# A fused graph network on one core: the relation stage loads and compares a chunk's types in two parts, and its gathers run one chunk further ahead of its scatters

**Profiler page.** One profiled execution on the slowest core, in us unless ns is written; L12 is line 12 of the kernel. 1 busy time (PEld: TensorE's weight loads), 2 busy tenths in 40 slices (PEclk: granted clock), 3 DMA queues, 4 the chain that ended last, 5 costly groups with the idle time before them and its releaser, 6 DMA issues. The chain is left out here.

```text
span 4979.0 us, 30430 instructions
## 1 busy us (share of the span) xinstructions
PE 2353.3 (47%) x8870; PEld 1415.7 (28%) x8870; DVE 2972.3 (60%) x3595; ACT 933.8 (19%) x1345; POOL 3530.3 (71%) x3150
## 2 busy tenths in 40 slices
PE   7810156665577760000433222167663756656563
PEld 3400033343344440000433222022221433333332
DVE  8865166665677765566532222066664778778784
ACT  0011011211344431111000000044442111111110
POOL 8877676663777717777488888777774577777774
PEclk9955555555799985555555555588886777777776
DMA  1044243432344432222122222345442011110100
GB/s 27 10 123 134 35 89 88 87 84 68 100 143 144 146 125 64 63 77 64 12 5 5 5 5 5 46 141 156 153 148 63 19 31 27 25 31 21 31 25 11
DMA packets 347736, 327.80 MB, mean 66 GB/s; under 512 B 223248, under 2 KB 295835, under 8 KB 346365
## 3 DMA queue, kind: packets, MB, share of 16 engines
q1 hardware_dynamic: 84368, 236.67, 13.3%
q0 software_dynamic: 144256, 45.62, 10.4%
q10 hardware_dynamic: 118944, 43.56, 3.6%
HBM read 170.38 MB, written 156.58 MB: 66 GB/s over the span
## 5 line engine op out<-in xcount | busy, mean ns | idle before, releaser
L1352 POOL DMA_INDIRECT sum_table<-e_add_rows,e_add_idx x392 | 657.1, 1676 | 173.8 <-issue 118.0
L1704 POOL DMA_INDIRECT out_x<-g_out_rows,end_index x392 | 401.2, 1023 | 224.0 <-issue 122.2
L533 POOL DMA_INDIRECT d_ring<-g_table,pos x392 | 392.9, 1002 | 217.9 <-issue 124.2
L533 POOL DMA_INDIRECT c_ring<-x_table,pos x392 | 396.3, 1011 | 204.1 <-issue 121.9
L533 POOL DMA_INDIRECT g_ring<-x_table,pos x392 | 418.8, 1068 | 172.2 <-issue 119.1
L533 POOL DMA_INDIRECT b_ring<-h_table,src x392 | 404.9, 1033 | 180.0 <-issue 116.0
L343 POOL DMA_INDIRECT x_dst<-in_x,dst x392 | 436.2, 1113 | 133.5 <-issue 133.5
L533 POOL DMA_INDIRECT f_ring<-con_table,pos x392 | 419.3, 1070 | 133.7 <-issue 126.8
L1880 PE MATMUL g_pX<-w,g_h_T 128*128 128x512 f32 x784 | 442.7, 716 | 114.9 <-DVEq L1740 114.8
L1617 PE MATMUL f_pH<-f_T,w2in 128*128 128x448 f32 x672 | 316.8, 617 | 277.8 <-DVE f_T L1509 277.8
L1399 PE MATMUL e_pS<-e_values,e_equal 128*128 128x17 f32 x784 | 168.8, 374 | 418.9 <-DVEq L1372 418.9
(11 more groups left out here) (342 smaller groups left out, 5250.4 us busy)
## 6 DMA issues: line engine op xcount, KB each, us to landing
f_sums<-sum_table ACTq DMA_DIRECT2D x126, 238.0 KB
sum_table<-c_zero SPq DMA_DIRECT2D x39, 715.0 KB, 5.3
g_table<-c_g SPq DMA_DIRECT2D x42, 448.0 KB, 2.5
g_etype<-in_etype_rows SPq DMA_DIRECT2D x14, 1204.0 KB
h_table<-a_xp SPq DMA_DIRECT2D x28, 560.0 KB, 3.2
a_x<-in_x SPq DMA_DIRECT2D x28, 448.0 KB, 5.0
b_h_node<-h_table ACTq DMA_DIRECT2D x28, 448.0 KB, 4.6
b_x_node<-in_x SPq DMA_DIRECT2D x28, 448.0 KB, 3.5
```

The source lines that it names most:

```text
L533: pool.indirect_dma_start(out=ring[:, t, :], out_offset=None, in_=table, in_offset=bass.IndirectOffsetOnAxis(ap=idx[:, c * C + t:c * C + t ...
L1352: pool.indirect_dma_start(out=g.sums[b], out_offset=bass.IndirectOffsetOnAxis(ap=aidx[:, c % 2, t:t + 1], axis=0), in_=add[:, c % 2, t, :] ...
L1704: pool.indirect_dma_start(out=g.out, out_offset=bass.IndirectOffsetOnAxis(ap=g.endI[:, n:n + 1], axis=0), in_=out[:, c % 2, t, :], in_offs ...
```

**Old kernel.**

| | before |
| --- | --- |
| median of 3 runs | 4964.66 us (4962.52 to 4970.22) |
| the profiled execution, its own time | 4980.69 us |
| span of its profile | 4979.0 us |
| relation stage in the span | from about 3808 us to the end |
| VectorE busy over the span | 2972.3 us (60%) |
| GpSimd busy over the span | 3530.3 us (71%) |
| TensorE matmuls busy over the span | 2353.3 us (47%) |

**Reference program.**

```python
x = h[src]
y = h[dst]
c = w_comp[etype]
xb = jnp.einsum('ei,bio->ebo', x, weight)
msg = jnp.einsum('eb,ebo->eo', c, xb)
x_hat = x @ A1_w.T + A1_b
y_hat = y @ A2_w.T + A2_b + rel_emb[etype]
a = jnp.tanh(jax.nn.relu(jnp.sum(x_hat * y_hat, axis=-1) / scale))
...
nei = jax.ops.segment_sum(a[:, None] * msg, dst, num_segments=N)
...
curr = h[src[last_e]] @ self_loop_weight
h_new = jnp.where((in_deg > 0)[:, None], nei + curr, jnp.zeros_like(nei))
return jax.nn.relu(h_new)
```

**Patch.** Three things are changed. The types are loaded in two parts, of 16 and of 12 columns, each as soon as the quads that read its place in the chunk before have been multiplied (four quads, then seven). They are compared in two parts, the first where the whole was compared, the second at the end of `messages`; TensorE waits for the second only ahead of quad 4. And GpSimd's order becomes gather 0, 1, 2, 3, scatter 0, gather 4, scatter 1, and so on, with scatters 11, 12 and 13 at the end.

```diff
+QE = 4
...
+        parts = (slice(0, 4 * QE * P), slice(4 * QE * P, C * P))
...
+        type_here = [S("type_here0"), S("type_here1")]
...
             for c in range(EC):
-                if c:
-                    sp.wait_ge(rel_done, c * Q)
-                sp.dma_start(etype[:], g.etype_rows[c * CE:(c + 1) * CE].partition_broadcast(NREL)).then_inc(type_here, 16)
+                for i, to in enumerate(parts):
+                    if c:
+                        sp.wait_ge(rel_done, (c - 1) * Q + (QE, Q)[i])
+                    sp.dma_start(etype[:, to], g.etype_rows[c * CE + to.start:c * CE + to.stop].partition_broadcast(NREL)
+                                 ).then_inc(type_here[i], 16)
...
                 gather_rows(pool, g.T3, ring[:, c % 2], g.posI, c, rows[c % 2])
-                if c > 1:
-                    scatter(c - 2)
-            scatter(EC - 2)
-            scatter(EC - 1)
+                if c > 2:
+                    scatter(c - 3)
+            for c in range(EC - 3, EC):
+                scatter(c)
...
-            def one_hot(c):
-                dve.wait_ge(type_here, c * 16 + 16)
-                nc.vector.tensor_scalar(onehot, etype[:], g.relid[:, 0:1], None, ALU.is_equal).then_inc(hot_ready, 1)
+            def one_hot(c, i):
+                to = parts[i]
+                dve.wait_ge(type_here[i], c * 16 + 16)
+                nc.vector.tensor_scalar(onehot[:, to], etype[:, to], g.relid[:, 0:1], None, ALU.is_equal).then_inc(hot_ready, 1)
...
                 if c + 1 < EC:
-                    one_hot(c + 1)
+                    one_hot(c + 1, 0)
                 dve.wait_ge(squashed, c + 1)
...
                 dve.drain().then_inc(cr.owned, 1)
+                if c + 1 < EC:
+                    one_hot(c + 1, 1)
...
-            one_hot(0)
+            one_hot(0, 0)
+            one_hot(0, 1)
...
-                pe.wait_ge(hot_ready, c + 1)
+                pe.wait_ge(hot_ready, 2 * c + 1)
...
                 for q in range(2, Q):
+                    if q == QE:
+                        pe.wait_ge(hot_ready, 2 * c + 2)
                     relation(c, q)
```

More of the change, by code:

```diff
@@ L1682, in stage_relations @@
         rows, scattered = [SW("rows0"), SW("rows1")], [SW("scattered0"), SW("scattered1")]
-        (ring_free, type_here, h_ready, hot_ready, turned, turned_sb, rel_done, rel_sb, bases_done, bases_used,
+        type_here = [S("type_here0"), S("type_here1")]
+        (ring_free, h_ready, hot_ready, turned, turned_sb, rel_done, rel_sb, bases_done, bases_used,
          scored, squashed, masked, out_ready) = (S(x) for x in (
-             "ring_free", "type_here", "h_ready", "hot_ready", "turned", "turned_sb", "rel_done", "rel_sb",
+             "ring_free", "h_ready", "hot_ready", "turned", "turned_sb", "rel_done", "rel_sb",
              "bases_done", "bases_used", "scored", "squashed", "masked", "out_ready"))
```

**After the run.** The edit saved 1.6% of the run time.

| | before | after |
| --- | --- | --- |
| median time | 4967.44 us (4962.52 to 4973.55, 4 runs) | 4889.19 us (4877.32 to 4891.27, 4 runs) |
| ratio, 95% interval | | 0.9837 (0.9817 to 0.9857) |
| span of the profiled execution | 4979.0 us | 4875.6 us |
| first gather of the relation stage | 3807.32 us | 3789.46 us |
| relation stage, first gather to end | 1171.7 us | 1086.1 us |

The change makes the kernel 78 us faster. So stages are compared here from their own first gather to the end of the span, one trace for each kernel: 85.6 us less, which lies inside the interval of the times (71 to 91 us).

A forecast was written before the change was run, and what follows sets the result against it. The prediction took GpSimd to bound the relation stage: 3808 + 1061 = 4869 us, with 9 us of landing 4878 against 4979, 101 us less; a few us off for short waits left 93, so 4872 us, range 4852 to 4912.

The forecast's parts named there:

- VectorE's chunk would fall from 78.5 to about 65 us: Relation stage: with the types loaded in two parts VectorE's waits are nearly gone, its chunk falling from 78.5 to about 65 us.
- GpSimd would then pace the stage: Relation stage: once VectorE's waits are nearly gone, GpSimd's indirect DMAs set the pace at 75.8 us a chunk.
- A gap-free GpSimd needs the order as well: Ends of the relation stage: a fourth early gather and three scatters kept for the end let GpSimd work without a gap.
- The better pace alone would give 13 x 2.7 = 35 us, and the reordering the rest: Relation stage: GpSimd's pace taken alone gives 35 us; reordering fills the early hole and keeps three scatters for the end.
- The sum of GpSimd's work, 1061 us: Relation stage: 784 indirect DMAs, 418.8 + 401.2 us busy and 119.1 + 122.2 us of issue, run without a gap from 3808 us.
- The landing after the last of them: End of the span: 9 us of landing, from 46 us after the last finished rows, of which last scatters take about 37.
- the 101 us of the bare sum: Whole span: GpSimd's gap-free work plus landing ends at 4878 us against 4979, 101 us less.
- short waits left over: Relation stage: a few us taken off the 101 us gain for remaining short waits, which leaves 93 us.
- The way to a slower kernel that the prediction named: Relation stage: GpSimd's DMAs stretch, pace stays at 78 us, a late scatter adds 36 us, about 5000 us; slower: chance 0.03.
- a scatter left over at the end: End of the relation stage: in the slower case, a scatter moved behind the last gather adds its 36 us.

**Why the prediction was right, and the terms that were off.**

The time was forecast to fall by 93 us, to 4872 us (4852 to 4912), and fell by 78 us, to 4889.19 us. The main cause of the 78 us is that the wait for the edge types left VectorE's chain while GpSimd, the next limit, was kept full from the first gather to the last scatter. VectorE's wait for types fell from 180.7 to 27.0 us and GpSimd's wait for finished rows from 101.8 us to none. That wait is what came back: in the relation stage, from its first gather to its end, 101.8 us of it went, GpSimd's own work grew by 14 us and the landing at the end by 2 us, and the stage became 86 us shorter. Each half does less alone: with only the loads split the kernel took 4923.82 us against 4972.96 for the kernel before, run along with it (ratio 0.9912), and with only the new order 4968.9 us (0.9994, interval 0.9980 to 1.0008).

- **VectorE's chunk would fall from 78.5 to about 65 us.** Right: 65.5 us where gathered rows are ready, and 65 to 66 us through the whole stage when half of the scatters were left out.
- **GpSimd would then pace the stage.** Right. The late chunks are 77 us apart and VectorE waits 12 us in each for gathered rows; with half of the scatters left out the stage was 96 us shorter.
- **A gap-free GpSimd needs the order as well.** Right. With only the loads split, and the old order of gathers and scatters, GpSimd stood 22.0 us before scatter 0 and 14.5 + 3.7 us in the last two scatters, and the stage was 34 us longer (1120 against 1086 us).
- **The better pace alone would give 13 x 2.7 = 35 us, and the reordering the rest.** Wrong in its shares. GpSimd's pace in the middle of the stage fell by less than 1 us a chunk (78.3 to 77.6 us with the loads split alone) and not by 2.7, and still the split alone gave 51 us of the stage, because faster VectorE work also shortens GpSimd's holes at both ends, from 90 to 40 us. The forecast of the whole change did not suffer from it: it was added up from GpSimd's work and not from these shares.
- **The sum of GpSimd's work, 1061 us.** Here the prediction was too low. The same 784 indirect DMAs took 410.9 + 425.8 us busy and 119.1 + 119.5 us of issue, 1075 us, 14 us more than before. The landing after the last of them took 10.8 us (4864.8 to 4875.6 us) and not 9. These two terms, 16 us, are the difference between the 101 us of the bare sum and the 85.6 us measured. The forecast took 8 us off the 101 for short waits left over, which brought it nearer to the result for the wrong reason: GpSimd had no such waits left.
- **The way to a slower kernel that the prediction named: GpSimd's DMAs stretch beside denser VectorE work, and the pace stays at 78 us.** Half of its mechanism was there. The pace in the late chunks is about 77 us, not 75.8. Its other half, a scatter left over at the end, did not come: the last finished rows were ready at 4807 us and GpSimd reached them without a wait.

Where do the 14 us come from? GpSimd's busy time rose by 16.7 us and its gaps of issue fell by 2.7 us. An indirect DMA mostly takes 0.94 us (gather) or 0.98 us (scatter) on GpSimd. Those that took over 0.2 us more are 64 of the 784 before and 93 in the changed kernel, up to 2.8 us long; what all 784 took above the usual time adds up to 66 us before and 82 us after, which is the whole rise. The long ones stand beside certain VectorE operations. The timeline of the changed kernel, twice:

```profile
4226.26 1.62 POOL L534 DMA_INDIRECT g_ring<-x_table,pos  x1 [0.30 <-issue]
4226.48 1.28 DVE L1736 TENSOR_SCALAR g_etype<-g_etype,relid 86x2048 f32<-86x2048 int32 x1
...
4227.93 1.09 DVE L1766 TENSOR_TENSOR g_message<-g_message,norm_bank 128x896 f32<-128x896 f32 x1
4228.18 0.94 POOL L534 DMA_INDIRECT g_ring<-x_table,pos  x1 [0.30 <-issue]
...
4229.09 1.69 DVE L1768 TENSOR_TENSOR g_message<-g_message,g_rel 128x896 f32<-128x896 f32 x1
...
4229.43 2.18 POOL L534 DMA_INDIRECT g_ring<-x_table,pos  x1 [0.30 <-issue]
...
4230.85 2.02 DVE L1771 TENSOR_TENSOR_SCAN g_running<-g_mask,g_message 128x896 f32<-128x896 f32 x1
...
4231.91 2.22 POOL L534 DMA_INDIRECT g_ring<-x_table,pos  x1 [0.30 <-issue]
4232.99 1.02 DVE L1736 TENSOR_SCALAR g_etype<-g_etype,relid 86x1536 f32<-86x1536 int32 x1
```

```profile
4246.86 1.83 DVE L848 TENSOR_TENSOR g_out_rows<-g_out_rows,g_running 128x896 f32<-128x896 f32 x1
4246.92 2.60 POOL L534 DMA_INDIRECT g_ring<-x_table,pos  x1 [0.30 <-issue]
```

In the relation stage of the changed kernel all 28 compares of types (L1736) have a long DMA beside them, and so has each of the 14 executions of L1417, L1768, L1771, L848 and L1782, which all read two full tiles of SBUF. Beside the 14 executions of L1766 and the 28 of L138, which read one tile of SBUF and one of PSUM (`norm_bank`), no DMA is long. The ends tie them together too: an indirect DMA that starts within L1768 or L848 ends 0.8 to 0.9 us after it, however early it began (4231.61 us after an end at 4230.78, 4249.52 after one at 4248.69). VectorE executes the same operations in both kernels, except that 14 compares became 28 shorter ones. Before, 13 executions of these lines (two of them compares) fell into GpSimd's idle time; now none can. What the DMAs took above their usual time goes against GpSimd's wait for finished rows in all six traces: 60 us with 180.2 us of wait (half of the scatters left out), 61 with 105.9 (the new order alone), 66 with 101.8 (before), 79 with 40.2 (the split alone), and 82 and 86 with none (the changed kernel, and the same with whole compares). That fits well, but no run took these VectorE operations away, so the cause is argued and not shown. The split compares are not it: with whole compares the DMAs took no less.

The Trainium skill, in "SBUF — State Buffer", section "Who interferes with whom", says that a VectorE instruction with two SBUF inputs contends with a GpSimd instruction that reads SBUF. The long gathers beside L1768 and L848, which have two SBUF inputs, agree with it, and so does the gather beside L1766, which took its usual 0.94 us: one input of L1766, `norm_bank`, lies in PSUM. But two such inputs are not what all long DMAs have in common: the compares read one tile of SBUF and one value for each partition, and each of the 28 had a long DMA beside it.

**What to carry to other kernels.**

When a wait is taken from the chain that sets the pace, look up the next resource, add up all its work in the stage, and ask where its idle time lies: that time bounds the gain. Here 86 of 102 us came back, and only because the order of GpSimd's queue was changed in the same step. A change of order that is worth nothing alone can be worth 34 us once another wait is gone, so the two should be tried together before one is thrown away. An engine's idle time may also hide slow instructions of its own; when it is filled, count some per cent more work than its old busy time shows (here 820.0 us became 836.7 us). And don't look for the gain in the pace alone: here the pace in the middle hardly moved, and the time came back at the two ends of the stage.

**What the runs showed of the hardware.**

- The load of the types went about with its size. The whole, 1204 KB, took about 26 us; a part of 516 KB landed in less than 14 us. At the stage's start, where both parts are issued together at 3790.3 us, the first (688 KB) let its compare start 16 us later and the second 27 us later, and before the change the whole took 27 us there, so nothing was lost by loading in two parts.
- GpSimd's issue of an indirect DMA took 1.25 to 1.29 us with its gap when undisturbed, and up to 2.9 us with its gap beside some VectorE operations in the changed kernel; over its stage the mean was 1.37 us, which is 77 us for the 56 of a chunk, the late pace.
- In the changed kernel's stage every VectorE operation with two full tiles of SBUF as inputs on five lines (L1417, L1768, L1771, L848, L1782: 70 of 70) and every compare of types (28 of 28) had an indirect DMA of over its usual time beside it, up to 2.6 us and not 0.94 or 0.98; operations with one input in PSUM (L1766, L138: 42) had none.
